# Graph attention and expert attention woven into one stage, with row-tiled fp32 scores and a feature-major mix

### Which function is being tuned?

```python
x = x + gru_conv(norm(x), adj); x = x + thirty_steps(norm(x))      # untouched
# graph attention, every batch
X, q, k = lrelu(n @ W_lin + b), lrelu(n @ W_q), lrelu(n @ W_k)     # n = norm(x), split in 4 heads
A = adj * sigmoid(q @ k.T * HD**-0.5); dis = where(A.sum(-1) > 0, A.sum(-1)**-0.5, 0)
x = x + layernorm((dis[:, None] * A * dis[None, :]) @ X) * g + b
# expert attention
sx = norm(x) @ hl_w + hl_b                                         # per head
q, k, v = sx @ wq[h, e], sx @ wk[h], sx @ wv[h]                    # 4 query sets (experts) per head
out = softmax(q @ k.T * HD**0.5 + causal) @ v                      # per head and expert; 0 where sx == 0
gs = softmax(concat_e(out) @ gate_w + gate_b)
mixed = (out * gs).sum(experts)
resid = sx[arange(nh), arange(nh)]                                 # head h of BATCH h, for all batches
fx = layernorm(mixed + resid) * g + b                              # within each head's 32 features
hx = relu(fx @ fc1 + b1) @ fc2 + b2                                # masked where fx == 0
fout = layernorm(hx + fx) * g2 + b2n
x = x + fout * softmax(fout @ fgate_w)                             # one weight per head
```

### Which lines change?

The two attention functions become one, `attentions`. Batches go in a new order, own ones first, and every engine has a written-out list of steps, with waits between them.

- Expert scores: the operands are no longer cut into an upper and a rest part for three passes over 128 rows with zero-padded keys. They stay fp32, and the four heads, each on its 32 rows, write four PSUM banks. The maxima do the same for two heads in two banks. The maxima before used the upper part alone.
- Each kind has one set of banks for all rounds: four for the scores (`p_t`), two for the maxima (`p_m`).
- ScalarE exponentiates two heads in one instruction; VectorE reduces two heads in one.
- The outputs are not turned to token-major. The gate weights are turned and widened by `to_head` matmuls, multiplied into the outputs, and summed over experts by matmuls with `centre`, which subtracts each head's mean.
- Gain and offset of the two expert norms are applied by ScalarE as it leaves PSUM; ScalarE also does the normalising of `x` for the projections.

```diff
-                dve.tensor_copy(ku[:, q, :, :], kT[:, q, :, :])
...
-            product(pe, bank, (ku[:, q, h, keys], kr[:, q, h, keys]), (qu[:, q, :, queries], qr[:, q, :, queries]),
-                    False, True).then_inc(s["t_psum"], 1)
+            for e in range(E):
+                for h in range(H):
+                    pe.matmul(p_t[:, h, e * P:(e + 1) * P], pick[rows(h), h, e, :], topT[rows(h), b % 2, queries],
+                              start=e == 0 and frm != to, stop=False, tile_position=(h * HD, 0), skip_group_check=True)
+            for h in range(H):
+                last = pe.matmul(p_t[:, h, :], kv[rows(h), b % 2, 0, keys], qT[rows(h), b % 2, :, queries],
+                                 start=False, stop=True, tile_position=(h * HD, 0), skip_group_check=True)
...
+            for e in range(count):
+                for k in range(2):
+                    h = 2 * pair + k
+                    pe.matmul(p_m[:, k, e * width:(e + 1) * width],
+                              qT[rows(h), b % 2, start + e, to * P:(to + 1) * P], kv[rows(h), b % 2, 0, 0:width],
+                              start=e == 0, stop=False, tile_position=(h * HD, 0), skip_group_check=True)
...
-                    for e in range(E):
-                        last = pe.transpose(p_v[:, j, e * P:(e + 1) * P], outT[:, j, e, :], ident[:, :])
-                dve.tensor_reduce(mixed[:, :, :], prod[:, :, :, :].rearrange("p j e c -> p j c e"), AX.X, ALU.add)
+        def widen_gates(b):
+            for j in range(J):
+                for e in range(E):
+                    last = pe.matmul(p_t[:, 2 + j, e * P:(e + 1) * P], to_head[:, e, :], gateT[:, j * P:(j + 1) * P],
+                                     start=True, stop=True)
+        def mix(b):
+            for j in range(J):
+                for e in range(E):
+                    pe.matmul(f0[:, j * P:(j + 1) * P], prodT[:, j, e, :], centre[:, :], start=e == 0, stop=False, skip_group_check=True)
+                last = pe.matmul(f0[:, j * P:(j + 1) * P], resid[:, j * P:(j + 1) * P], centre[:, :], start=False,
+                                 stop=True, skip_group_check=True)
...
+        def batch(i):
+            return (i + B_HEAD) % B
...
+        maxima(1, 0, 0)
+        pe.wait_ge(s["att_ready"], 16)
+        scores(0, 0)
+        pe.wait_ge(s["top_ready"], 7)
+        maxima(1, 0, 1)
+        pe.wait_ge(s["sx_ready"], 4)
+        turn_heads(4)
+        pe.wait_ge(s["y_ready"], 7)
+        turn_result(7)
```

More of the change, by code:

```diff
@@ L1101, in graph_attention @@
[L1101 to L1111, removed]
@@ L1118, in graph_attention @@
[L1118 to L1128, removed]
-    def heads(t):
-        return t.rearrange("p j (h e) -> p (j h) e", h=H)
-    def per_head(t):
-        return t.rearrange("p (g o) -> p g o", o=1).broadcast_to([P, J * H, HD])
@@ L1542, in expert_attention, with tiles, rows, heads @@
     s = {n: sem(n) for n in names}
-    norm_s = [{n: sem(f"norm{k}_{n}") for n in ("kept", "var", "rstd", "mid", "unit", "gain")} for k in range(2)]
     stored = c["stored"]
+    def batch(i):
+        return (i + B_HEAD) % B
+    def tiles(i):
+        return slice(batch(i) * J, (batch(i) + 1) * J)
+    def rows(h):
+        return slice(h * HD, (h + 1) * HD)
+    def heads(t):
+        return t.rearrange("p j (h e) -> p (j h) e", h=H)
     def spread(a, width):
@@ new lines, in turn_x, with project_qk @@
+        def turn_x(i):
+            pe.wait_ge(s["xn_ready"], i + 1)
+            for j in range(J):
+                last = pe.transpose(f0[:, j * P:(j + 1) * P], xn[:, i % 2, j, :], ident[:, :])
+            last.then_inc(s["xT_psum"], 1)
+        def project_qk(i):
+            pe.wait_ge(s["xT_ready"], i + 1)
+            for n in range(2):
+                last = pe.matmul(p_qk[:, n * N:(n + 1) * N], w[:, 1 + n, :], xT[:, i % 2, :], start=True, stop=True)
+            last.then_inc(s["qk_psum"], 1)
@@ new lines, in turn_adj, with by_head @@
+        def turn_adj(i):
+            pe.wait_ge(adj_loaded[i % 2], 16 * (i // 2 + 1))
+            for m in range(J):
+                for j in range(J):
+                    last = pe.transpose(p_adj[:, m * N + j * P:m * N + (j + 1) * P],
+                                        adj[:, i % 2, j, m * P:(m + 1) * P], ident[:, :])
+            last.then_inc(s["adj_psum"], 1)
+        def by_head(dst, i, stat):
+            for m in range(J):
+                for h in range(H):
+                    last = pe.matmul(dst[rows(h), :], stat(m, h), weights[:, i % SLOTS, h, m * N:(m + 1) * N],
+                                     start=m == 0, stop=m == J - 1, tile_position=(0, h * HD), skip_group_check=True)
+            return last
@@ new lines, in degree_rows, with degrees, result @@
+        def degree_rows(i):
+            pe.wait_ge(s["ah_ready"], i * 2 + 2)
+            by_head(f0, i, lambda m, h: c["ones"][:, 0:HD]).then_inc(s["degT_psum"], 1)
+        def degrees(i):
+            pe.wait_ge(s["degT_ready"], i + 1)
+            for j in range(J):
+                last = pe.matmul(f1[:, j * H:(j + 1) * H], degT[:, i % 2, j * P:(j + 1) * P], head_row[:, :],
+                                 start=True, stop=True)
+            last.then_inc(s["degree_psum"], 1)
+        def result(i):
+            pe.wait_ge(s["lin_dis_ready"], i + 1)
+            by_head(a0, i, lambda m, h: lin_dis[:, i % 2, m, rows(h)]).then_inc(s["yT_psum"], 1)
@@ new lines, in turn_result, with turn_heads @@
+        def turn_result(i):
+            pe.wait_ge(s["yT_ready"], i + 1)
+            for j in range(J):
+                last = pe.transpose(a1[:, j * P:(j + 1) * P], yT[:, i % 2, j * P:(j + 1) * P], ident[:, :])
+            last.then_inc(s["y_psum"], 1)
+        def turn_heads(i):
+            pe.wait_ge(s["heads_xn"], i - B_OWN + 1)
+            for j in range(J):
+                last = pe.transpose(f0[:, j * P:(j + 1) * P], heads_xn[:, i % 2, j, :], ident[:, :])
+            last.then_inc(s["heads_xT_psum"], 1)
@@ new lines, in multiply_heads, with turn_ex @@
+        def multiply_heads(i):
+            pe.wait_ge(s["heads_xT"], i - B_OWN + 1)
+            r = rows(i - B_OWN)
+            pe.matmul(f1[r, :], w_hl[:, r], heads_xT[:, i % 2, :], start=True, stop=True,
+                      tile_position=(0, r.start), skip_group_check=True).then_inc(s["heads_psum"], 1)
+        def turn_ex(b):
+            pe.wait_ge(s["ex_ready"], b + 1)
+            for j in range(J):
+                last = pe.transpose(f0[:, j * P:(j + 1) * P], ex[:, j, :], ident[:, :])
+            last.then_inc(s["exT_psum"], 1)
@@ new lines, in multiply_sx, with keys_values @@
+        def multiply_sx(b):
+            pe.wait_ge(s["exT_ready"], b + 1)
+            pe.matmul(f1, w_hl, exT[:, :], start=True, stop=True).then_inc(s["sx_psum"], 1)
+        def keys_values(b):
+            pe.wait_ge(s["sx_ready"], b + 1)
+            pe.matmul(a0, w_kv[:, 0, :], sxT[:, b % 2, :], start=True, stop=True)
+            for j in range(J):
+                last = pe.matmul(a1[:, j * D:(j + 1) * D], sxT[:, b % 2, j * P:(j + 1) * P], w_kv[:, 1, :],
+                                 start=True, stop=True)
+            last.then_inc(s["kv_psum"], 1)
@@ L1686, in weighed_values, with values @@
+            for h in range(H):
+                last = pe.matmul(p_t[:, h, :], kv[rows(h), b % 2, 0, keys], qT[rows(h), b % 2, :, queries],
+                                 start=False, stop=True, tile_position=(h * HD, 0), skip_group_check=True)
+            last.then_inc(s["t_psum"], 1)
+        def values(b, to):
+            rounds = (0,) if to == 0 else (1, 2)
+            pe.wait_ge(s["weighed"], b * 6 + 2 * rounds[-1] + 2)
             for n in rounds:
                 for h in range(H):
-                    rows = slice(h * HD, (h + 1) * HD)
@@ L1689, in weighed_values, with weight_sums @@
[L1689 removed]
+                    last = pe.matmul(p_a[rows(h), :], kv[:, b % 2, 1, (n // 2) * D + h * HD:(n // 2) * D + (h + 1) * HD],
+                                     weights[:, (b * 3 + n) % (2 * SLOTS), h, :], start=n == rounds[0],
                                      stop=n == rounds[-1], tile_position=(0, h * HD), skip_group_check=True)
             last.then_inc(s["values_psum"], 1)
[L1693 to L1695 removed]
+        def weight_sums(b):
+            for n in range(3):
+                to = ROUNDS[n][1]
@@ new lines, in final_gates @@
+        def final_gates(b):
+            pe.wait_ge(s["fo_ready"], b + 1)
+            for j in range(J):
+                last = pe.matmul(f0[:, j * H:(j + 1) * H], foT[:, j * P:(j + 1) * P], w_fgate, start=True, stop=True)
+            last.then_inc(s["f_psum"], 1)
+        turn_adj(0)
+        turn_x(0)
+        pe.wait_ge(s["xT_ready"], 1)
+        turn_x(1)
+        project_lin(0)
+        project_qk(0)
+        pe.wait_ge(s["xT_ready"], 2)
+        turn_x(2)
+        pe.wait_ge(s["lin_ready"], 1)
@@ new lines, in tensor @@
+        project_lin(1)
+        score(0)
```

(464 more changed lines are left out.)

1523 lines of the change are left out of this document (743 added, 780 removed).

### What does the profiler show before the change?

How to read it: one execution, slowest core, us unless ns; L and a number is a source line. 1 busy time by engine, 2 the same in 40 slices (tenths; PEclk the granted TensorE clock), 3 DMA queues, 4 the chain that set the end, 5 groups by cost and what they waited for, 6 DMA issues and landing times. The chain is left out here.

```text
span 694.0 us, 12982 instructions; the slowest of 8 cores (690.2 to 694.0 us)
## 1 busy us (share of the span) xinstructions
PE 622.4 (90%) x4404; PEld 458.8 (66%) x4404; DVE 502.2 (72%) x1607; ACT 372.7 (54%) x1030; POOL 362.0 (52%) x599
## 2 busy tenths in 40 slices
PE   2989999998999999999999999799777899999932
PEld 1778888885777777777777776455454677776621
DVE  5444554458999999999999999258847536576773
ACT  1123222335888898889988996355421434433310
POOL 2441111116899999999999998036644302131221
PEclk9999999999999999999999999699975999999975
DMA  7110000000000000000000000111000000000000
GB/s 198 34 52 16 1 2 30 1 1 0 2 1 2 1 1 1 2 1 2 1 2 1 1 1 1 30 47 47 2 1 0 1 1 2 1 1 10 1 9 15
DMA packets 11190, 9.13 MB, mean 13 GB/s; under 512 B 3061, under 2 KB 10614, under 8 KB 11126
## 3 DMA queue, kind: packets, MB, share of 16 engines
q1 hardware_dynamic: 10624, 8.29, 4.3%
q10 hardware_dynamic: 502, 0.01, 0.0%
HBM read 7.77 MB, written 0.52 MB: 12 GB/s over the span
## 5 line engine op out<-in xcount | busy, mean ns | idle before, releaser
L848 POOL TENSOR_TENSOR r_scale<-r_spread,minus_half 128x2 f32<-128x2 f32 x240 | 169.2, 705 | 31.2 <-DVE r_spread L968 19.0
L60 DVE BATCH_NORM_STATS2 r_bn<-r_h 128x6 f32<-128x256 f32 x240 | 103.8, 433 | 8.3 <-ACT r_h L911 2.5
L911 ACT ACTIVATE r_h<-r_h 128x256 f32<-128x256 f32 x240 | 98.7, 412 | 0.0
L854 POOL TENSOR_SCALAR r_h<-r_h,r_scale 128x128 f32<-128x128 f32 x210 | 79.3, 378 | 0.0
L950 DVE TENSOR_SCALAR r_h<-r_h,r_scale 128x128 f32<-128x128 f32 x240 | 73.6, 307 | 1.6 <-POOL r_scale L848 1.6
L891 PE MATMUL c_gate<-ffn_w,r_hT 128*128 128x128 f32 x384 | 68.3, 300 | 0.0
L83 POOL TENSOR_TENSOR rstd<-var,minus_half 128x2 f32<-128x2 f32 x32 | 23.2, 725 | 67.9 <-DVE var L77 67.9
L891 PEld LDWEIGHTS c_gate<-ffn_w,r_hT 128*128 128x128 f32 x384 | 50.0, 190 | 11.5
L1820 ACT ACTIVATE t_weights<-t_scores 128x512 f32<-128x512 f32 x48 | 28.7, 598 | 53.0 <-PE t_scores L194 52.8
L968 DVE TENSOR_SCALAR r_spread<-r_bn 128x2 f32<-128x2 f32 x240 | 51.9, 217 | 0.1
L2070 POOL TENSOR_TENSOR e_norm_rstd<-e_norm_var,minus_half 128x8 f32<-128x8 f32 x8 | 13.9, 1743 | 71.8 <-DVE e_norm_var L1986 71.8
(11 more groups left out here) (343 smaller groups left out, 1655.9 us busy)
## 6 DMA issues: line engine op xcount, KB each, us to landing
g_adj<-in_adj SPq DMA_DIRECT2D x8, 256.0 KB, 3.4
a_adj<-in_adj SPq DMA_DIRECT2D x8, 256.0 KB, 2.6
x<-in_x SPq DMA_DIRECT2D x8, 128.0 KB, 7.9
g_w<-in_conv SPq DMA_DIRECT2D x1, 576.0 KB, 9.2
g_w<-in_conv SPq DMA_DIRECT2D x1, 512.0 KB, 7.8
out<-x SPq DMA_DIRECT2D x4, 128.0 KB, 1.8
g_w<-in_wih SPq DMA_DIRECT2D x1, 384.0 KB, 9.8
w_late<-in_w_late SPq DMA_DIRECT2D x1, 322.0 KB
```

The source lines that it names most:

```text
L60: return dve.bn_stats(six, two_tiles.rearrange("p t d -> p d t"))
L848: pool.tensor_tensor(scale[:, g, :], spread[:, g, :], c["minus_half"][:, 0:TG], ALU.pow)\
L854: pool.tensor_scalar(h[:, g, a, :], h[:, g, a, :], scale[:, g, a:a + 1], 1.0, ALU.mult, ALU.mult)\
L911: act.activation(h[:, g, :, :], h[:, g, :, :], ACT.Silu).then_inc(silu_done, 1)
```

### How fast was the old version?

| what | value |
|---|---|
| time, median of three (lowest, highest) | 696.16 us (696.06, 697.18) |
| the profiled execution, its time and span | 695.94 us, span 694.0 us |
| spans of the eight cores | 690.2 to 694.0 us |
| busy: TensorE, VectorE, ScalarE, GpSimd | 90%, 72%, 54%, 52% |
| TensorE busy in 560 to 580, 580 to 600 us | 19.48, 19.68 us of 20 |
| TensorE busy in 660 to 680 us, granted clock | 8.48 us of 20, 0.68 |
| VectorE busy in 480 to 500, 600 to 620 us | 16.68, 11.23 us of 20 |

### What did the forecast say?

The prediction took TensorE as the limit in the expert part, with idle time and low clock in the graph part. It summed 696 - 34 (idle time, clock) - 4 (less work) + 8 (single buffers) = 666 us, range 645 to 687.

### Faster or slower?

Change in run time: -2.8%.

The changed kernel took 677.61 us (median of four runs, 675.33 the lowest) against 696.63 us for the kernel before on the same chip: 19 us less, a ratio of 0.972 with a 95% interval of 0.969 to 0.974. The ratio leaves out one execution of 709.5 us, in which the cores of one die ran at a lower clock; the median counts it. The profiled span is 675.0 us on core 5, the slowest of cores with 669.5 to 675.0 us; before it was 694.0 us, also on core 5.

The account below looks back on a forecast made before the run.

Parts of the forecast that it names:

- the closing chain: After the last exponential, about 38 us: claimed to keep its length, as steps leave VectorE but hops over TensorE come.
- the new order: Last stage, from about 440 us: own batches go first, so expert work fills the graph part; the gain's claimed source.
- Work on TensorE falls by only a few us.: Last stage: savings on scores and subtraction against dearer maxima and mix; 4 us less in the forecast sum.
- The scores and the subtraction of their maxima: Expert scores on TensorE, four heads at once: 22 us less in twelve rounds, and an estimated 6 us from the subtraction.
- The maxima were to cost 9 us more: Expert maxima on TensorE, full fp32 with two heads at once: 24 rounds cost 27 us, an estimated 9 us more.
- The mix was to cost 15 us more: Widening the gates, mixing and centring in fp32 on TensorE: 4.8 us a batch, some 15 us more in all.
- 34 us of idle time and low clock: TensorE idles some 22 us at 460 to 660 us, loses about 12 us around 500 to 540 us; most regained.
- single buffers cost 8 us: One buffer for maxima and one for scores make TensorE wait for VectorE and ScalarE: 8 us lost.

### Why was the prediction right, and where its gain was too large?

The forecast was 666 us with a range of 645 to 687 us; 677.6 us lies in it, and the way was right. The gain was forecast at 30 us and is 19 us. The mechanism was right in its main part, and one step, the closing chain, was wrong.

**The main cause** is the new order, as forecast: expert work fills the waits of the graph part and keeps TensorE at full clock there. With all graph steps put back in front of all expert steps, and only the waits between them adapted, the kernel took 710.1 us instead of 677.6 us, and its first expert exponential came at 552.4 us instead of 521.0 us. The kernel before had it at 544.4 us. The order alone would not have been enough: row tiling keeps TensorE's work from growing. With each head's scores computed again in three passes over 128 rows, in the new order, the kernel took 702.5 us, no less than the kernel before.

**"Work on TensorE falls by only a few us."** It fell by 12 us. The scores and the subtraction of their maxima were to save 28 us. Per round of four heads they now take 0.91 + 0.33 us in the chain of waits, and took 4 x (0.75 + 0.22) us: 31.7 us less in twelve rounds. The maxima were to cost 9 us more. For a pair of heads the products take 1.06 us and took 2 x 0.40 us, and the mask takes 0.33 us and took 2 x 0.23 us, which the forecast had left out; so it is 3 us more in 24 rounds. The mix was to cost 15 us more. At full clock the widening takes 1.98 us, the mixing 2.2 us and the centring of the last norm 0.9 us a batch, and the old turning took 0.87 us, so it is 4.2 us a batch and 17 us. In sum this is -12 us at full clock, not -4 us.

The Trainium skill, page "TensorEngine Tiling (Array Packing)", section "Theoretical Speedup", gives up to four times for a small dimension of 32. The trace agrees: one fp32 product of 256 columns over all 128 rows takes 0.43 us, so by estimate four of 512 columns one after the other would take 3.5 us, and four side by side over 32 rows each took 0.91 us, 3.8 times less.

**"Of 34 us of idle time and low clock I expect most; single buffers cost 8 us."** Up to the last exponential I expected 30 us, 4 of them from less work. The trace has 27.5 us there (655.0 to 627.5 us), but that the two figures are so near is luck, for 12 us come from less work. TensorE's idle time between 460 us and the last exponential fell from 21.4 to 9.8 us. Low clock cost TensorE's work some 11 us between 500 and 560 us before, and costs some 5 us now, both estimates from its busy time and the granted clock: a new low stretch, 0.74 in 600 to 620 us, has come. So idle time and low clock together gave some 18 us where 26 us were forecast. The single buffers were priced too high: between 500 and 630 us TensorE waited 2.8 us in all for the reductions of the maxima, and the trace shows no wait there for ScalarE to free the score banks. What was missed is the new low stretch. The two cores that kept full clock there needed 102.3 and 102.4 us from the first to the last exponential, and the four cores with 0.66 to 0.74 needed 106.5 to 107.9 us. Seven products put into TensorE's waits near 606 us saved nothing on the slowest core (678.3 us); what sets off this low clock is open.

**The step that failed: "the closing chain, about 38 us, keeps its length: steps leave VectorE but hops over TensorE come."** It grew from 39.0 to 47.5 us. I counted steps, and neither how long each takes at the clock that TensorE has there nor which of them the chain waits for. Before, the last batch was mixed by eight turnings, which ran while VectorE computed the gates, and three VectorE steps. These pieces are from the chain of waits of the kernel before; `e_g_scaled` are the gates, and line 60 is the first step of the norm:

```profile
661.20 0.87 PE t_pair L1744 x8
...
664.07 0.20 DVE e_g_scaled L1958
...
664.37 1.29 DVE e_prod L1966 x2
...
667.62 1.81 DVE e_mixed L1971
...
669.91 0.62 DVE e_norm L60 x4
```

Now it is mixed by sixteen widening and twenty mixing instructions, and all of them come after the gates. The chain of waits of the changed kernel from 590 us on has the widening (line 1390) three times, at full clock, in the low stretch in the middle and in the closing chain:

```profile
594.82 1.98 PE t_scores L1390 x16
...
610.35 3.71 PE t_scores L1390 x16
...
641.05 0.60 PE t_turned L1382 x2
...
642.76 3.78 PE t_scores L1390 x16
646.54 1.42 issue
647.97 2.05 PE t_turned L1399 x8
650.01 0.43 PE t_turned L1401 x2
650.44 1.71 PE t_turned L1399 x8
652.15 0.44 PE t_turned L1401 x2
...
652.61 0.63 DVE t_u L60 x4
```

The same sixteen instructions take 1.98 us at 2.4 GHz and 3.78 us at 1.2 GHz. TensorE had been idle for 2.7 us before 639.7 us, waiting for VectorE and GpSimd, and the granted clock then was 0.50. Taken apart, the closing chain of core 5 is, in microseconds:

| stretch | before | changed |
|---|---|---|
| start of the last exponential to the end of the gates (`e_g_scaled`, `t_g_scaled`) | 9.3 | 13.2 |
| from there to the product (before) or the widening (changed) | 0.1 | 2.0 |
| product and sum, or widening, product and mixing, to the norm | 5.5 | 9.9 |
| norm to the end | 24.1 | 22.4 |

The third row grew by the price of fp32 at low clock: with bf16 operands in the mix alone it fell from 9.9 to 4.7 us, the whole chain to 42.6 us and the kernel to 667.4 us. The second row is the turning of the gates to feature-major and ScalarE's copy. The 3.9 us of the first row were not taken apart by a run. By the trace 1.6 us of them are steps of the third batch that TensorE takes between the last value products and the last sums, and 0.9 us are sums of which 96 products are left at the end (2.80 us) where it was 64 (1.93 us).

With filling products in the chain's waits, which held the clock at 0.83, the chain fell to 43.1 us and the kernel took 674.3 us. This shows that the low clock costs time in the chain, but 2.6 of these 4.4 us were saved behind the norm, where the kernel before had a low clock too; from the widening to the norm it is 1.1 us, as the fill itself stands in the way there. The Trainium skill, page "TensorE: Matmul & The Clock Gate", Part 1, says that "the default state is throttled, and activity releases the throttle"; the closing chains of these kernels agree, with a granted clock of 0.50 where TensorE works in short pieces between waits and 0.83 where they are filled.

### What carries over to other kernels?

Two stages of which one waits and the other saturates an engine are worth weaving, even at an unchanged sum of work: fill the waits of the first with the work of the second, and measure the gain by when the saturated part begins. Look for the price of such a rewrite in the closing chain, where nothing overlaps. Work moved from VectorE to fp32 TensorE products is paid in full where TensorE is saturated, and took nearly twice as long at the end (3.78 against 1.98 us), where TensorE waits and its clock is low. List for the last batch which steps the chain waits for, and not only how many there are. Row tiling is a way to keep fp32 for products over 32 rows: four of 512 columns took 0.91 us here, about the time that one over 128 rows would take by estimate.

### What did the runs show of the hardware that was not expected?

- Adding work to TensorE made a latency chain shorter: 53 products of no use in its waits, a granted clock of 0.83 instead of 0.59 and 0.50, and 43.1 instead of 47.5 us from the last exponential to the end.
- Cores with the same program differ in where their clock falls. In the changed kernel core 5 stood at 0.50 from about 608.6 to 618.5 us, while cores 0 and 1 kept 1.00 to 620 us and needed 102.4 and 102.3 us from the first to the last exponential instead of 106.5 us. With the waits near 606 us filled, the slowest core, 6, was at 1.00 there and fell at 618 us for about 3 us, with no gain in the whole.
- Widening over 16 rows costs as much as over 128: 1.98 us for eight fp32 products of 128 columns, 0.25 us each, against 0.22 us for those of the mixing over 128 rows (0.89 us for four). In these rows the price does not go by the rows in use. The type does matter: in bf16 the same widening took 1.03 us instead of 3.78 us at the 1.2 GHz level.
